# Bias rows first: one matmul of ones with a repeated row for all tiles of a bank

### Which function is being tuned?

```python
# deformable layer (0, 2, 3), z = the layer's input, C = 128
dw     = gelu(bn(depthwise_conv3x3(z) + dw_b))
offset = dw @ w_off + b_off          # 72 columns     } one map of
mask   = softmax(dw @ w_msk + b_msk) # 36 columns     } 108 columns
y      = dcn_core(z @ w_in + b_in, offset, mask)      # bilinear gathers
y      = y @ w_out + b_out           # 128 columns
x1     = z + layer_norm(y)
x      = x1 + layer_norm(gelu(x1 @ w_fc1 + b_fc1) @ w_fc2 + b_fc2)
# scan layer (1), its last line
x      = x + gelu(xm @ fc1_w.T + fc1_b) @ fc2_w.T + fc2_b
```

### What was edited?

In the four places the bias matmul moves ahead of the products. It is one matmul for all tiles of the bank: the row of ones against the bias row, repeated over the tiles by a stride of zero. It starts the accumulation (start=True); the products of all tiles then accumulate onto it, and the last one of the bank stops it. The waits stand where they stood. The input projection keeps its bias matmul per tile.

```diff
+                e.matmul(m.pc[0:112, :].rearrange("p (t c) -> p t c", c=128), m.ones0[0:1, 0:112], bc(m.rowb, 1, 4), start=True,
+                         stop=False)
                 for t in range(4):
                     for f in range(4):
-                        e.matmul(m.pc[0:112, t * 128:t * 128 + 128], m.lht[f][:, t * 112:t * 112 + 112], m.lfc2[:, f, :],
-                                 start=(f == 0), stop=False)
-                    ins = e.matmul(m.pc[0:112, t * 128:t * 128 + 128], m.ones0[0:1, 0:112], m.rowb, start=False,
-                                   stop=True)
+                        ins = e.matmul(m.pc[0:112, t * 128:t * 128 + 128], m.lht[f][:, t * 112:t * 112 + 112], m.lfc2[:, f, :],
+                                       start=False, stop=(t == 3 and f == 3))
                 ins.then_inc(s["p_pc"], 1)
...
+            e.matmul(m.r[1][0:n, 0:nt * 108].rearrange("p (t c) -> p t c", c=108), m.ones[0:1, 0:n], bc(m.bom[l], 1, nt),
+                     start=True, stop=False)
             for i in range(nt):
-                e.matmul(m.r[1][0:n, i * 108:i * 108 + 108], m.htc[:, i * 128:i * 128 + n], m.wom[l][:, :], start=True,
-                         stop=False)
-                ins = e.matmul(m.r[1][0:n, i * 108:i * 108 + 108], m.ones[0:1, 0:n], m.bom[l], start=False,
-                               stop=True)
+                ins = e.matmul(m.r[1][0:n, i * 108:i * 108 + 108], m.htc[:, i * 128:i * 128 + n], m.wom[l][:, :], start=False,
+                               stop=(i == nt - 1))
             ins.then_inc(s["p_r1"], 1)
...
+                e.matmul(bank[0:n, 0:nt * 128].rearrange("p (t c) -> p t c", c=128), m.ones[0:1, 0:n],
+                         bc(m.row[0:1, 128:256], 1, nt), start=True, stop=False)
                 for i in range(nt):
-                    e.matmul(bank[0:n, i * 128:i * 128 + 128], m.yt[:, i * 128:i * 128 + n], m.wout[:, :], start=True,
-                             stop=False)
-                    ins = e.matmul(bank[0:n, i * 128:i * 128 + 128], m.ones[0:1, 0:n], m.row[0:1, 128:256], start=False,
-                                   stop=True)
+                    ins = e.matmul(bank[0:n, i * 128:i * 128 + 128], m.yt[:, i * 128:i * 128 + n], m.wout[:, :], start=False,
+                                   stop=(i == nt - 1))
                 ins.then_inc(s["p_r0"], 1)
...
+                e.matmul(bank[0:n, 0:nt * 128].rearrange("p (t c) -> p t c", c=128), m.ones[0:1, 0:n],
+                         bc(m.row[0:1, 256:384], 1, nt), start=True, stop=False)
                 for i in range(nt):
                     for f in range(4):
-                        e.matmul(bank[0:n, i * 128:i * 128 + 128], m.ht[:, f, i * n:i * n + n], m.fc2[:, f, :],
-                                 start=(f == 0), stop=False)
-                    ins = e.matmul(bank[0:n, i * 128:i * 128 + 128], m.ones[0:1, 0:n], m.row[0:1, 256:384], start=False,
-                                   stop=True)
+                        ins = e.matmul(bank[0:n, i * 128:i * 128 + 128], m.ht[:, f, i * n:i * n + n], m.fc2[:, f, :],
+                                       start=False, stop=(i == nt - 1 and f == 3))
                 ins.then_inc(s["p_r0"], 1)
```

### Where does the old version spend its time?

One profiled execution on the slowest core, in us unless ns is written; L12 is line 12 of the kernel. 1 busy time (PEld: TensorE's weight loads), 2 busy tenths in 40 slices (PEclk: granted clock), 3 DMA queues, 4 the chain that ended last, 5 costly groups with the idle time before them and its releaser, 6 DMA issues.

```text
span 29808.1 us, 287351 instructions
## 1 busy us (share of the span) xinstructions
PE 22658.6 (76%) x94224; PEld 14342.0 (48%) x94224; DVE 22829.2 (77%) x36118; ACT 12217.9 (41%) x21747; POOL 21878.7 (73%) x21172
## 2 busy tenths in 40 slices
PE   5588788787877888777878788777877787777444
PEld 4444455454544455444544454445544454445433
DVE  2398988989689879897799959986899869884212
ACT  1144444444444445444444444444444444443000
POOL 5777777777677777777677767776677767576767
PEclk7798888888888889888888888888988888887666
DMA  3212122221221222212222122212222121112221
GB/s 77 70 58 68 52 76 64 60 68 54 72 62 57 65 70 64 64 54 66 62 65 68 52 74 58 61 54 70 62 60 62 56 72 54 47 50 68 63 58 53
DMA packets 2410662, 1854.55 MB, mean 62 GB/s; under 512 B 1686546, under 2 KB 2045508, under 8 KB 2409164
## 3 DMA queue, kind: packets, MB, share of 16 engines
q0 software_dynamic: 677376, 1388.62, 15.4%
q1 hardware_dynamic: 1731788, 447.55, 6.7%
HBM read 1569.35 MB, written 265.21 MB: 62 GB/s over the span
## 4 chain that ended last, share of the span: by engine, by line
DVE 32%; PE 28%; POOL 17%; issue 13%; ACT 6%; DMA 1%; SPq 1%; DVEq 0%; ACTq 0%; POOLq 0%
POOL d_g L761 17%; DVE l_wk L1349 7%; DVE l_wk L1326 6%; PE d_p L1052 6%; PE l_acc L1034 5%; DVE l_wk L1343 5%; DVE d_g L1369 4%; PE d_pr L1200 3%; DVE l_wk L1328 2%; PE d_pr L1254 2%; ACT l_pm L812 2%; PE d_pr L1087 2%; PE d_pr L1066 1%; ACT L988 1%; PE d_pr L1247 1%
## 5 line engine op out<-in xcount | busy, mean ns | idle before, releaser
L761 POOL DMA_INDIRECT d_g<-table,d_idx x21168 | 21878.5, 1034 | 7886.6 <-issue 6402.6
L1034 PE MATMUL l_acc<-l_wk,c_ident 128*128 128x448 f32 x14336 | 7285.4, 638 | 384.9 <-DVE l_yx L1314 298.5
L1052 PE MATMUL d_p<-d_g,c_ident 128*128 128x128 f32 x43200 | 6013.0, 303 | 1955.5 <-DVE d_g L1369 1952.8
L1052 PEld LDWEIGHTS d_p<-d_g,c_ident 128*128 128x128 f32 x43200 | 5877.4, 218 | 3015.6 <-DVE d_g L1369 2067.6
L1339 DVE TENSOR_TENSOR l_wk<-l_wk,l_pb 128x896 f32<-128x896 f32 x3584 | 3816.9, 1065 | 1581.6 <-PE l_pb L1003 1577.0
L812 ACT ACTIVATE l_pm<-l_wk,l_a 128x448 f32<-128x448 f32 x3584 | 2270.9, 634 | 6219.4 <-DVE l_wk L1326 6203.8
L1034 PEld LDWEIGHTS l_acc<-l_wk,c_ident 128*128 128x128 f32 x14336 | 3171.3, 223 | 2453.9 <-issue 2276.4
L1349 DVE TENSOR_TENSOR l_wk<-l_wk,l_pc 128x896 f32<-128x896 f32 x3584 | 3795.7, 1059 | 20.7 <-ACT l_carry L793 16.5
L1326 DVE TENSOR_TENSOR_SCAN l_wk<-l_pm,l_carry,l_wk 128x448 f32<-128x448 f32 x3072 | 3498.6, 1139 | 4.9 <-ACT l_pm L812 2.6
L1369 DVE TENSOR_TENSOR d_g<-d_g,d_wt 128x512 f32<-128x512 f32 (+1 forms) x1248 | 798.0, 692 | 2204.3 <-DMA d_g<-table,d_idx 2204.1
L1343 DVE TENSOR_TENSOR_SCAN l_wk<-l_wk 128x224 f32<-128x224 f32 x3584 | 2422.1, 676 | 0.3
(11 more groups left out here) (180 smaller groups left out, 23375.1 us busy)
## 6 DMA issues: line engine op xcount, KB each, us to landing
d_g<-table,d_idx POOLq DMA_INDIRECT x21168
table<-d_pst SPq DMA_DIRECT2D x2376, 64.0 KB
hd<-d_hst SPq DMA_DIRECT2D x168, 224.0 KB
d_htc<-hd SPq DMA_DIRECT2D x144, 256.0 KB
d_xin<-mid SPq DMA_DIRECT2D x112, 224.0 KB, 3.1
mid<-d_xo SPq DMA_DIRECT2D x192, 128.0 KB, 1.9
d_xres<-mid SPq DMA_DIRECT2D x192, 128.0 KB, 2.1
d_xin<-in_x SPq DMA_DIRECT2D x56, 224.0 KB, 3.4
```

The lines of the kernel that those rows point to most:

```text
L761: e.indirect_dma_start(out=m.g[Q % SLOTS][:, j, :], out_offset=None, in_=m.table[k % 2], in_offset=bass.IndirectOffsetOnAxis(ap=m.idx[G % ...
L1034: ins = e.matmul(m.acc[:, h, 0:448], m.ident[:, :], m.hb[x % 4][:, h, :], start=(n == 0), stop=(n == 15))
L1052: ins = e.matmul(m.p0[:, t % 2 * 128:t % 2 * 128 + 32 * w], m.ident[:, :], m.g[Q % SLOTS][:, w * p:w * p + w, 32 * r:32 * r + 32], start=( ...
```

### How long did it take before?

| what | value |
|---|---|
| time, median of 3 runs (lowest to highest) | 29,863.57 us (29,856.42 to 29,863.9) |
| profiled execution: its own time, its span | 29,810.02 us, 29,808.1 us |
| granted TensorE clock, mean | 0.848 |
| PE, weight loads (PEld), DVE, ACT, POOL busy | 76%, 48%, 77%, 41%, 73% |
| chain that ended last | DVE 32%, PE 28%, POOL 17%, issue 13%, ACT 6% |
| bias, MLP of the deformable layers (L1256) | 1,200 instructions, 128 columns: 358 us busy |
| bias, output projection (L1235) | 1,200 instructions, 128 columns: 319 us busy |
| bias, offsets and masks (L1214) | 1,200 instructions, 108 columns: 318 us busy |
| bias, MLP of the scan layer (L1167) | 448 instructions, 128 columns: 105 us busy |
| products, output projection (L1233) | 1,200 instructions |
| products, offsets and masks (L1212) | 1,200 instructions |
| gathers (L761 on POOL) | 21,168, mean 1,034 ns, 21,878.5 us busy |

### Faster or slower?

The changed kernel took 29,624.51 us (median of 4 runs, 29,586.68 to 29,630.04) against 29,863.74 us before (4 runs, 29,856.42 to 29,879.81) on the same chip.

A forecast was written before the change was run, and what follows sets the result against it. GpSimd's gathers and the scan's loop of VectorE and TensorE were taken as the bounds. About 550 us of TensorE, 0.37 on the path (200 us), half lost to gather waits, left 100 us: 29,765 us, between 29,640 and 29,860.

The forecast's parts named there:

- where TensorE's time goes: Four bias places on TensorE: fewer, wider bias passes and products in runs, together about 550 us of TensorE saved.
- 190 us for the output projection: Output projection: 1.7 us per pair becomes 1.06, 0.65 us saved 288 times, 190 us of TensorE.
- 105 us for the second MLP layer: Second MLP layer: bias time falls from 0.84 to 0.48 us, 0.36 us saved 288 times, 105 us of TensorE.
- The prices of the bias passes: Merged bias passes on TensorE: estimated at 0.24 us for 256 columns, 0.40 for 432 and 0.48 for 512.
- the share on the path: Chain that ended last: 28% on TensorE, busy 76%, so 0.37 of its saving lies on the path, 200 us.
- half of the gain taken off as longer waits of VectorE for gathers: VectorE's waits for gathers: about half of the 200 us on the path comes back there, leaving 100 us, 0.33%.
- the way to the other side: Gathers on GpSimd: denser VectorE work stretches each by 5 ns, costing 105 us, 29,930 us; slower by over 0.2%: 0.08.

### Why was the prediction wrong?

**The main cause of the measured outcome.** The change takes away most places where TensorE goes over between a one-row operand (the ones) and one of 128 rows. Each such change of operand lengthens the pass ahead of it and the one behind it: they stand 200 to 213 ns from the next start, against 112 ns for a pass of 128 columns in a run, at the full clock. A group of offsets had eight such changes and has two, a scan layer's bank of four tiles the same; a pair of the output projection or of the second MLP layer had four and has two. This freed 531 us of TensorE in the four places. Beside it, passes that the change doesn't touch took 146 us less, as they ran more often at the full clock (granted clock 0.855 against 0.848). Of the 677 us in all, 239 reached the end. With all bias rows of a bank ahead of the products but not merged, so with every pass of the kernel before and only the changes of operand gone, the ratio to the kernel before was 0.9913, as good as the 0.9919 of the change; with the bias first tile by tile, so with all the changes and all the passes, it was 0.9996. It is the operand's shape that counts, and not that the data are others: where a pass of the gathers' sums (128 rows) is followed by one of the depthwise convolution (128 rows of other data), the distance in the changed kernel is 112 ns in 106 of 108 places. The cost isn't tied to a single row either: at the full clock a pass of the scan's sums takes about 469 ns, against 377 in a run, before a pass with an operand of eight rows, and as long before one whose operand has 128 rows and 40 columns. Which property of the shape makes it dear stays open.

**Right in sum, in part by luck: where TensorE's time goes.** The prediction read from the starts that one-row and 128-row passes that alternate stand 0.21 us apart and products in a run 0.145 us, and summed 550 us of TensorE. The banks of the trace give 531 us. But two of its terms miss by almost the same amount in opposite directions: 190 us for the output projection (131 measured) and 105 us for the second MLP layer (164 measured). The prices of the bias passes behind the sum were right only for pairs. In a run of one-row passes the distance is 112 ns as well, and so the prediction could not tell that merging the rows is not what pays.

**Near, and not shown to be more than that: the share on the path.** The prediction took 28% of the chain that ended last over 76% of busy time, 0.37. Over four kernels whose TensorE time fell by 207, 656, 677 and 1,109 us the time fell by 83, 259, 239 and 390 us, shares of 0.35 to 0.40. With 0.37 of 677 us alone, the forecast would have been 250 us against 239 measured. The chain is a shaky source for it, though: in two kernels of nearly the same time it spends 16% and 21% on TensorE.

**Wrong: half of the gain taken off as longer waits of VectorE for gathers.** This halving took the forecast from 200 to 100 us. Without it the forecast would have stood at 200 us of gain; 239 us were measured. The return that it names did happen. VectorE's waits for TensorE fell by 519 us in all, and its waits for gathers rose by 322 us (2,248.0 to 2,570.3), so 0.62 of the first came back; in the three other kernels with less TensorE time it was 0.51 to 0.58. But what is left after that return is already the gain: with some smaller terms, the 223 us by which the profiled spans differ. The prediction took the return from the 200 us that its path share had left of 550, and so took it off a second time. That the path share holds the return already is a reading that fits these four kernels; no run changes the return alone. GpSimd's account says the same from the other side. It is at work or between issues for 28,281 of 29,808 us; its waits for TensorE to free the gathers' buffers went from 597.5 to 336.9 us, and in all it waits 316 us less and works or stands between issues 93 us more, 223 us less span. The prediction had these waits before it, 1,484 us in all, room enough for 250 us.

**Left out: passes that the change doesn't touch.** The prediction's sum holds only the four places. The 146 us that the other passes lost with the higher granted clock stood at nothing in it; at its own share of 0.37 they are worth 54 us. With the merged bias matmuls executed twice, the four places held TensorE 55 us longer than before, the other passes 262 us less, and the kernel was still about 83 us faster than before. Why the granted clock rose stays open.

**Came in part: the way to the other side.** That denser work of VectorE would stretch the gathers by 5 ns each, 105 us: the mean went from 1,034 to 1,037 ns, 77 us in all, which is part of the 93 us above. In the kernel with the rows first but not merged, which is as fast, it was 1,035 ns and 31 us.

**What happens at a change of operand.** The Trainium skill, "TensorE: Matmul & The Clock Gate", section "Part 2: What happens when you issue a matmul", says that TensorE can fetch the next weights while a matmul still runs, either if the row groups don't conflict or into a background buffer. The trace agrees for runs of products: passes 112 ns apart although a weight load lasts 192 ns in the median. The same page of the Trainium skill, in "Part 3: Packing small matmuls — row/col tiling", says that a load overlaps a running matmul only where the row groups differ. The trace doesn't bear out that "only": loads overlap between passes of the same 128 rows, and it is the passes beside a change from one row to 128 that stand 200 to 213 ns apart. The measurement decides.

The weight loads of the changed kernel (start us, length us, engine, line) show it at one bank of the output projection, with the matmuls that belong to them:

```profile
12009.86 0.29 PEld L1232 LDWEIGHTS d_pr<-c_mix 1*128 1x128 f32 x2
...
12010.48 0.52 PEld L1235 LDWEIGHTS d_pr<-d_wout,d_yt 128*128 128x128 f32 x4 [0.33 <-issue]
12010.48 0.71 PE L1235 MATMUL d_pr<-d_wout,d_yt 128*128 128x128 f32 x4
12010.92 0.10 PEld L1003 LDWEIGHTS l_pb<-l_spl,c_sel 96*128 96x128 bf16 x1
12011.03 0.35 PE L1003 MATMUL l_pb<-l_spl,c_sel 96*128 96x448 bf16 x1
```

The first load of the products (L1235) starts at 12,010.48 us, together with their first matmul, and the loads stand idle for 0.33 us before it: at the change nothing was fetched ahead. At the end of the products the load of the scan's matmul (L1003) starts 0.11 us before that matmul. Why the engine holds the load back at the change is not shown by these runs.

### What carries over to other kernels?

Before counting passes, count the places where TensorE goes over between operands of one row and of 128, and gather the one-row matmuls of a bank at one end of it; here 2,352 fewer passes brought nothing beyond that that the runs show. The input projection, which the change left alone, still alternates in this way: in the changed kernel's trace its products and bias passes mostly stand 200 to 213 ns apart. Price a matmul by the distance to the next start among the neighbours that it will have, not by a pair that stands between two changes. And where two engines wait for each other, do not take a longer wait off a gain that was already cut down to its share of the path: close the account of each engine, with its busy time, its issue gaps and its waits, and see what is left.

### What was not expected?

One-row passes in a run are nearly as cheap as products: eight of 108 columns took 1.07 us with the change at their end, against 0.98 us for eight products, and a second bias matmul right behind the first cost 216 ns a pass for 256 columns and 363 ns for 432. A kernel whose bias passes hold TensorE as long as before can still be faster, because its other passes run more often at the full clock. And the share of TensorE's time that reaches the end stayed between 0.35 and 0.40 from 207 to 1,109 us of saving, although the chain's share on TensorE fell from 28% to 16% between the kernel before and the changed one. That share of the chain after the change, 0.16 over 0.74 or 0.22, would have forecast 94 us of the 433 us saved by leaving out three rows; 149 us were measured, with 84 to 214 as the interval, so the runs don't decide against it.
